# A graph layer and a one-expert-per-row transformer layer on one core: where the output projection, layer norm and gate run, and where the first gathers are issued

## The chip, the cores and the metric

One Trainium2 chip, one core of it. The metric is the device time of one execution in microseconds (us), the median of the runs. Five engines work side by side, each with its own instruction queue, and they wait for each other on semaphores: TensorE (PE in the profile), VectorE (DVE), ScalarE (ACT), GpSimd (POOL) and SyncE (SP), which issues most DMAs.

## The reference

```python
x = x + gnn(_layernorm(x), adj)
# gnn: relu(x @ w_self.T + s[:, None] * sum(w_neigh, 1)), s = adj @ x[:, 0]
x = x + ffn(_layernorm(x))
# ffn, on 2048 rows of 256, 8 heads of 32, 8 experts of 256 x 1024 x 256:
q, k, v = x @ Wq + bq, x @ Wk + bk, x @ Wv + bv
attn = softmax(q @ k.T / sqrt(32))                       # per head
h = _layernorm(x + (attn @ v) @ Wo + bo) * ln_g + ln_b
probs = softmax(h @ gate_W + gate_b)
idx, gw = argmax(probs), max(probs)
out = (gelu(h @ W1[idx] + b1[idx]) @ W2[idx] + b2[idx]) * gw
```

## The kernel before

The program has four stages, each a block of its own. A block ends for all engines together: the next one begins when every engine has issued its last instruction of this one.

**Projection** (`phase_project`, from line 65) does the graph layer and makes Q, K (as two float16 halves, to DRAM) and V (float32, in `v_all`). The normed rows go to DRAM as `xn2`.

**Attention** (`phase_attend`, from line 463) runs 32 units. Unit u is head u // 4 and row group c = u % 4 of 512 query rows. A unit has 16 steps j, one for each tile of 128 keys. At each step TensorE makes the scores (line 685, "energy" below), ScalarE the exponential into `p_ring` (line 731), and TensorE a piece of the maxima for the unit two ahead (line 624), which VectorE reduces (line 748). After each four steps come the products with V (`values`, line 642), after each eight the sums of the probabilities (`sums`, line 655), whose pairs GpSimd adds first (line 601). At j == 8 `turn_maxima` and `over_column_tiles` run for the neighbouring units, and VectorE normalises (lines 772, 776). SyncE stores the result in the scratch `ot` (line 560). `p_ring` holds three groups of four steps, and the scores have two PSUM buffers, so TensorE is at most two steps ahead of ScalarE. In units 30 and 31 there are no pieces of maxima left to make.

One of 32 pieces of the expert weights is prepared in each unit, in one buffer `stage`: SyncE loads it (512 KB), GpSimd scales it (line 593), ScalarE rounds it to float16 (line 722) and GpSimd takes the remainder (line 609). Ahead of unit 0 SyncE issues, in this order, the first K and Q loads, weight piece 0, the row of maxima of unit 0 (line 554) and the eight loads of the routing weights (lines 806 to 813); TensorE makes the maxima of units 0 and 1.

**Routing** (`phase_route`, from line 818) has two parts. The first works on the 16 tiles of 128 rows in four groups: load `ot` and `xn2`, add the bias on GpSimd (line 910), multiply with Wo (`project`, line 1063), add on VectorE (line 947), layer norm (statistics, `variance`, `centre`, then `scale_shift`, whose reciprocal root is the GpSimd power of line 902), store to `hx`, transpose (line 1072), copy on ScalarE (line 1119) and multiply with the gate weights (line 1079). `project` and the transpose have two PSUM banks each, the copy two buffers. The second part makes the softmax, the argmax and the sorting of rows by expert into 23 slots of 128 from the logits (lines 987 to 1047). Its constants are made on GpSimd (lines 914 to 927) between the row groups. The gate weight of every row, `gw`, is stored as 2048 single elements (line 893). The indices for the gather, `from_row`, come near the end (line 1036), before the expert of each slot (lines 1038 to 1047).

**Experts** (`phase_experts`, from line 1127) works on the slots. GpSimd gathers the rows of a slot from `hx` with an indirect DMA (line 1183), five slots ahead; the first five wait at the start of the block for all stores to `hx`. SyncE copies the weights of the slot's expert within SBUF (line 1173, two times 512 KB), two slots ahead, after it has read the expert's number.

## Time and profile before

| | us |
|---|---|
| median of 3 runs | 870.03 (869.27 to 870.7) |
| profiled execution, its own time | 867.81 |
| span of its trace | 866.1 |
| TensorE busy | 747.4 (86%) |
| GpSimd busy | 528.6 (61%) |
| VectorE busy | 566.3 (65%) |
| ScalarE busy | 463.3 (53%) |
| mean granted TensorE clock | 0.936 of full |

The span runs from the first to the last instruction. The profiled execution's own time is 1.7 us longer than its span, and the median of the runs is 2.2 us above that execution. Busy times are of overlapping engines and do not add up to the span. A granted clock of 1.00 is 2.4 GHz, 0.50 is 1.2 GHz.

### The profile page before, as it was taken

The page shows a single profiled execution, that of the slowest core. Times are in us where ns is not written, and L with a number is a line of the kernel's source. Part 1 is how long each engine was busy: PE and PEld are TensorE (multiplying, and loading weights), DVE is VectorE, ACT ScalarE, POOL GpSimd, SP SyncE. Part 2 cuts the span into 40 slices and gives each one's busy share as a digit, 9 for nine tenths or more (in the row PEclk, how much of TensorE's full clock was granted, in tenths as well). Part 3 has the DMA queues.
Part 4 walks back from the last instruction along what each step waited for, and adds up shares of the span by engine and source line. Part 5 has one row for each costly group of instructions (what it writes and reads, how often), then busy time and mean ns, then how long its engine had stood idle before and what let it go on. Part 6 is the DMA issues. An engine that isn't in the chain of part 4 may idle for free. (4 is left out here: it accounts for less than half of the span.)

```text
span 866.1 us, 14545 instructions
## 1 busy us (share of the span) xinstructions
PE 747.4 (86%) x5083; PEld 336.7 (39%) x5083; DVE 566.3 (65%) x919; ACT 463.3 (53%) x935; POOL 528.6 (61%) x380
## 2 busy tenths in 40 slices
PE   3699848999999999999999999999756836999996
PEld 1477611222222222222222222222115636988885
DVE  5999338767777677776777767777016653656553
ACT  1577503666766667666666667666720104444442
POOL 2278732778878788787887878878845211333332
PEclk9699976999999999999999999999968758999998
DMA  9786432211212112121111211211116226676660
GB/s 332 310 273 218 139 108 37 80 33 36 80 33 66 50 36 80 33 63 53 35 63 51 60 37 53 63 33 51 32 49 207 67 46 242 240 262 240 234 248 17
DMA packets 64695, 95.07 MB, mean 110 GB/s; under 512 B 11884, under 2 KB 51760, under 8 KB 62448
## 3 DMA queue, kind: packets, MB, share of 16 engines
q1 hardware_dynamic: 61680, 86.00, 30.0%
q0 software_dynamic: 2944, 8.14, 3.3%
q8 instruction: 42, 0.69, 0.3%
q14 instruction: 29, 0.24, 0.1%
HBM read 55.24 MB, written 15.61 MB: 82 GB/s over the span
## 5 line engine op out<-in xcount | busy, mean ns | idle before, releaser
L731 ACT ACTIVATE p_ring<-ps_e 128x512 f32<-128x512 f32 x512 | 285.3, 600 | 186.1 <-PE ps_e L685 183.9
L748 DVE TENSOR_REDUCE max_part<-ps_m 128x1 f32<-128x1024 f32 x256 | 308.8, 1219 | 115.5 <-PE ps_m L624 114.3
L601 POOL TENSOR_TENSOR pair_sum<-p_ring 128x1024 f32<-128x1024 f32 x128 | 298.6, 2352 | 112.9 <-PE ps_d L655 94.4
L685 PE MATMUL ps_e<-q_st,k_st 98*128 98x512 f16 x512 | 197.2, 387 | 22.2 <-ACT p_ring L731 15.1
L624 PE MATMUL ps_m<-k_st,q_st 96*128 96x512 f16 x512 | 199.6, 397 | 10.9 <-DMA q_st<-qh_scratch 8.5
L685 PEld LDWEIGHTS ps_e<-q_st,k_st 98*128 98x128 f16 x512 | 48.9, 96 | 251.9 <-ACT p_ring L731 165.6
L642 PE MATMUL ps_o<-p_ring,v_all 128*32 128x512 f32 x1024 | 136.4, 605 | 1.0 <-ACT p_ring L731 1.0
L1276 ACT ACTIVATE hid<-ps_h,b_b 128x128 f32<-128x128 f32 x184 | 52.5, 370 | 71.5 <-DVE b_b L1294 49.9
L1189 POOL DMA_INDIRECT out<-out_b,to_row x23 | 25.4, 1105 | 94.2 <-DVE out_b L1318 92.6
L655 PE MATMUL ps_d<-pair_sum,ones_b 128*32 128x512 f32 x512 | 67.5, 599 | 2.3 <-POOL pair_sum L601 2.3
L624 PEld LDWEIGHTS ps_m<-k_st,q_st 96*128 96x128 f16 x512 | 49.8, 99 | 40.6 <-DVE max_part L748 13.6
L1214 PE MATMUL ps_h<-th,w1h_b 128*128 128x128 f16 x368 | 51.1, 221 | 6.4 <-DVE tl L1288 3.9
L1214 PE MATMUL ps_h<-tl,w1h_b 128*128 128x128 f16 x368 | 51.2, 221 | 0.0
L1214 PE MATMUL ps_h<-th,w1l_b 128*128 128x128 f16 x368 | 51.2, 221 | 0.0
L1220 PE MATMUL ps_y<-w2h,hid_l 128*128 x184 | 50.2, 273 | 0.0
L1220 PE MATMUL ps_y<-w2h,hid_h 128*128 x184 | 50.2, 273 | 0.0
L1220 PE MATMUL ps_y<-w2l,hid_h 128*128 x184 | 50.2, 273 | 0.0
L772 DVE RECIPROCAL inv<-ps_d 128x128 f32<-128x128 f32 x32 | 30.0, 936 | 25.0 <-PE ps_d L664 25.0
L642 PEld LDWEIGHTS ps_o<-p_ring,v_all 128*32 128x32 f32 x1024 | 20.1, 108 | 54.0 <-ACT p_ring L731 27.5
L1303 DVE TENSOR_SCALAR hid_h<-hid 128x512 f16<-128x512 f32 x46 | 19.5, 423 | 31.5 <-ACT hid L1276 30.3
L1183 POOL DMA_INDIRECT tok<-hx_scratch,from_row x23 | 22.6, 982 | 28.0 <-POOLq L818 21.3
L286 DVE CUSTOM_DVE_ANT_0 junk_v<-adj_b,xn 128x2048 f32<-128x2048 int32 x16 | 36.6, 2286 | 4.6 <-issue 4.0
(186 smaller groups left out, 982.8 us busy)
## 6 DMA issues: line engine op xcount, KB each, us to landing
adj_b<-in_adj SPq DMA_DIRECT2D x16, 1024.0 KB, 7.1
stage<-in_W SPq DMA_DIRECT2D x32, 512.0 KB, 4.0
w1h_b<-w1h SPq DMA_DIRECT2D x23, 512.0 KB
w1l_b<-w1l SPq DMA_DIRECT2D x23, 512.0 KB
k_st<-kh_scratch SPq DMA_DIRECT2D x24, 128.0 KB, 2.6
q_st<-qh_scratch SPq DMA_DIRECT2D x96, 32.0 KB, 2.4
x_all<-in_x SPq DMA_DIRECT2D x4, 512.0 KB, 5.7
kh_scratch<-qk SPq DMA_DIRECT2D x32, 64.0 KB, 3.3
```

The lines of the kernel that those rows point to most:

```text
L286: nc.vector.tensor_tensor_reduce(out=junk_v[:, :], in0=adj_b[:, t % RING, :], in1=xn0[:, :], scale=1.0, scalar=0.0, op0=ALU.mult, op1=ALU.add,
L601: nc.gpsimd.tensor_tensor(pair_sum[:, g % 2, :, :], tiles[:, 0:2, :], tiles[:, 2:4, :], ALU.add).then_inc(pairs_added, 1)
L624: m = nc.tensor.matmul(ps_m[j // 2 % 2][:, j % 2, :], q_st[0:QW, c, (j // NG) * P:(j // NG + 1) * P], k_st[0:QW, head % 2, (j % NG) * GW:( ...
L642: m = nc.tensor.matmul(ps_o[i * HD:(i + 1) * HD, :], v_all[:, KG * g + i, u // NG, :], p_ring[:, n % RING, i, :], start=g == 0, stop=g == ...
L655: m = nc.tensor.matmul(ps_d[i * HD:(i + 1) * HD, :], ones[:, :], pair_sum[:, i // 2, i % 2, :], start=half == 0, stop=half == 1, skip_grou ...
L685: nc.tensor.matmul(ps_e[j % 2][:, :], k_st[0:QM, head % 2, j * P:(j + 1) * P], q_st[0:QM, c, :], start=True, stop=True).then_inc(scores_do ...
L731: nc.scalar.activation(p_ring[:, n % RING, j % KG, :], ps_e[j % 2][:, :], ACT.Exp, scale=SCALE / MS).then_inc(probs_ready, 1)
L748: nc.vector.tensor_reduce(max_part[:, i:i + 1], ps_m[i % 2][:, :, :].rearrange("p a k -> p (a k)"), AX.X, ALU.max).then_inc(pair_max, 1)
L772: nc.vector.reciprocal(inv[:, :], ps_s[:, P:2 * P]).then_inc(inv_ready, 1)
L1214: return nc.tensor.matmul(ps_h[f // HALF][:, (f % HALF) * P:(f % HALF + 1) * P], w1_b[w][:, s % 2, kc, f * P:(f + 1) * P], x[:, s % 2, kc ...
L1220: return nc.tensor.matmul(ps_y[s % 2][:, 0:D], hid16[x][:, s % KEPT, f * P:(f + 1) * P], T[w][:, bass.ds(e, 1), f, :].rearrange("p a d -> ...
L1276: last = nc.scalar.activation(hid[:, f, :], ps_h[half][:, (f % HALF) * P:(f % HALF + 1) * P], ACT.Gelu_apprx_tanh, bias=b1_b[:, s % 2, f:f ...
```

## The change

The first part of routing moves into the attention block. Weight pieces 0 to 2 are prepared before unit 0, and SyncE issues pieces 1, 2 and 3 around the row of maxima and the routing weights, each behind the remainder of the piece before; ScalarE rounds these three before its first exponential, and GpSimd scales piece 3 before its first pair sum. So units 29 to 31 have no weight work. The bias bv @ Wo + bo is made in unit 0, and the first product with V waits for it. Row group 0 is projected in unit 30 (steps 2, 3, 6 and 7), group 1 in unit 31, group 2 after the last product with V, group 3 at the end; tiles 0 to 3 are transposed and gated in unit 31 (steps 10, 11, 14 and 15), the others behind it. There is one buffer each for the transpose and its copy, where there were two. Rows lie in buffers that are free by then (`stage`, a K buffer, the last part of `p_ring`), pieces of `ot` in the part of `v_all` of heads 0 to 3. The attention block ends when the four stores to `hx` have landed.

The routing block begins with the logits ready. GpSimd makes the constants at its start, waits for the stores to `hx`, `gw` among them, and for `from_row`, and issues the first five gathers. `from_row` is made first of what follows the inversion; `slot_w` comes after it instead of before the logits.

```diff
+        LATE = UNITS - 2
+        W_AHEAD = 3
...
+        ht_b = sb("ht_b", [P, KC, P])
...
+        last_ring = p_ring[:, (GROUPS * UNITS - 3) % RING, :, :].rearrange("p a q -> p (a q)")
+        rows_of = [buf.rearrange("p (t d) -> p t d", d=D) for buf in
+                   (stage[:, :], k_st[:, 0, :].bitcast(F32), last_ring[:, 0:GT * D], last_ring[:, GT * D:2 * GT * D])]
+        ps_wo, ps_ht, ps_gate = (ps_m[0][:, 0, 0:D], ps_m[0][:, 1, 0:D]), ps_m[1][:, 0, 0:D], ps_m[1][:, 1, 0:NT * E]
...
+            def load_rows(g):
+                if g == 0:
+                    sp.wait_ge(w_split, 4 * E)
+                elif g >= 2:
+                    sp.wait_ge(values_done, GROUPS * UNITS - 2)
+                    sp.wait_ge(pairs_added, GROUPS * UNITS - 2)
+                sp.dma_start(rows_of[g], dr["xn2"][g * GW:(g + 1) * GW, :].rearrange("(t p) d -> p t d", p=P)).then_inc(xr_in[g], 16)
+
+            def load_output(g):
+                sp.wait_ge(values_done, GROUPS * (UNITS - NG))
+                sp.wait_ge(o_stored, 16 * GT * (UNITS - NG + g + 1))
+                if g >= 2:
+                    sp.wait_ge(wo_done, GT * (g - 1))
+                for kc in range(KC):
+                    first = g % 2 * KC * GT + kc * GT
+                    sp.dma_start(v_all[:, first:first + GT, 0:D // 2 // HD, :].rearrange("p t h d -> p t (h d)"),
+                                 dr["ot"][g, :, kc * P:(kc + 1) * P, :].rearrange("t p q -> p t q")).then_inc(ot_in[g], 16)
+
+            def store_h(g):
+                sp.wait_ge(h_ready, GT * (g + 1))
+                sp.dma_start(dr["hx"][g * GW:(g + 1) * GW, 0:D].rearrange("(t p) d -> p t d", p=P),
+                             rows_of[g]).then_inc(h_stored, 16)
+
             load_k(0)
             for u in range(3):
                 load_q(u)
             load_weights(0)
+            load_weights(1)
             store_row(0)
+            load_weights(2)
             load_route_weights(sp, T, dr)
+            load_weights(3)
@@ -575,11 +623,24 @@
                     load_k(u // NG + 1)
                 if u + 1 < UNITS:
                     store_row(u + 1)
+                if u == LATE - 1:
+                    load_rows(0)
+                    load_rows(1)
                 if u:
                     store_output(u - 1)
-                if u + 1 < UNITS:
-                    load_weights(u + 1)
+                if u + 1 + W_AHEAD < UNITS:
+                    load_weights(u + 1 + W_AHEAD)
+                if u >= LATE - 1:
+                    load_output(u - LATE + 1)
+                if u == UNITS - 1:
+                    load_rows(2)
+                    load_rows(3)
+                    store_h(0)
             store_output(UNITS - 1)
+            load_output(NG - 1)
+            for g in range(1, NG):
+                store_h(g)
+            sp.wait_ge(h_stored, 16 * NG)
...
+            def add_bias(g):
+                pool.wait_ge(xr_in[g], 16)
+                if g == 0:
+                    pool.wait_ge(bias_ready, 1)
+                nc.gpsimd.tensor_tensor(rows_of[g], rows_of[g], rows["bo"][:, :].unsqueeze(1).to_broadcast([P, GT, D]),
+                                        ALU.add).then_inc(xr_ready, 1)
+
+            def rstd_of(g):
+                q = slice(g * GT, (g + 1) * GT)
+                pool.wait_ge(var_ready, g + 1)
+                nc.gpsimd.tensor_tensor(rstd[:, q], var[:, q], T["minus_half"][:, 0:GT], ALU.pow).then_inc(rstd_ready, 1)
+
+            for b in range(W_AHEAD):
+                scale_weights(b)
+                weights_lo(b)
+            scale_weights(W_AHEAD)
             for u in range(UNITS):
                 add_pairs(u, 0)
                 add_pairs(u, 1)
-                hi, lo = halves(u)
-                pool.wait_ge(w_hi, u + 1)
-                nc.gpsimd.tensor_tensor(lo, stage[:, :], hi, ALU.subtract).then_inc(w_split, 1)
+                if u + W_AHEAD < UNITS:
+                    weights_lo(u + W_AHEAD)
+                if u == LATE:
+                    rstd_of(0)
                 add_pairs(u, 2)
+                if u == UNITS - 1:
+                    add_bias(2)
                 add_pairs(u, 3)
-                if u + 1 < UNITS:
-                    scale_weights(u + 1)
+                if u + 1 + W_AHEAD < UNITS:
+                    scale_weights(u + 1 + W_AHEAD)
+                if u == LATE - 1:
+                    add_bias(0)
+                    add_bias(1)
+            rstd_of(1)
+            add_bias(3)
+            rstd_of(2)
+            rstd_of(3)
...
+                if n == 0:
+                    pe.wait_ge(bias_ready, 1)
...
+            def bias():
+                pe.wait_ge(w_in, 16 * N_ROUTE)
+                pe.wait_ge(bv_ready, 1)
+                for kc in range(KC):
+                    m = nc.tensor.matmul(ps_o[:, 0:D], ht_b[:, kc, :], wo[:, kc, :], start=kc == 0, stop=kc == KC - 1)
+                m.then_inc(bias_done, 1)
+
+            def project(t):
+                g, i = t // GT, t % GT
+                pe.wait_ge(ot_in[g], 16 * KC)
+                if t == 0:
+                    pe.wait_ge(pair_max, PAIRS * UNITS)
+                if t >= 2:
+                    pe.wait_ge(y_ready, t - 1)
+                for kc in range(KC):
+                    m = nc.tensor.matmul(ps_wo[t % 2], o_piece(g, kc, i), wo[:, kc, :], start=kc == 0, stop=kc == KC - 1)
+                m.then_inc(wo_done, 1)
+
+            def turn_row(t):
+                pe.wait_ge(h_ready, t + 1)
+                if t:
+                    pe.wait_ge(ht_ready, t)
+                for kc in range(KC):
+                    m = nc.tensor.transpose(ps_ht[:, kc * P:(kc + 1) * P], rows_of[t // GT][:, t % GT, kc * P:(kc + 1) * P],
+                                            ident[:, :])
+                m.then_inc(h_turned, 1)
+
+            def gate(t):
+                pe.wait_ge(ht_ready, t + 1)
+                for kc in range(KC):
+                    m = nc.tensor.matmul(ps_gate[:, t * E:(t + 1) * E], ht_b[:, kc, :], gate_w[:, kc, :],
+                                         start=kc == 0, stop=kc == KC - 1)
+                m.then_inc(gate_done, 1)
+
+            def turn_and_gate(t):
+                if t:
+                    gate(t - 1)
+                turn_row(t)
...
+                    if u == 0 and j == 3:
+                        bias()
+                    if u >= LATE and j in (2, 3, 6, 7):
+                        project(GT * (u - LATE) + (2, 3, 6, 7).index(j))
+                    if u == UNITS - 1 and j in (10, 11, 14, 15):
+                        turn_and_gate((10, 11, 14, 15).index(j))
             values(UNITS - 1, GROUPS - 1)
+            for t in range(2 * GT, 3 * GT):
+                project(t)
             sums(UNITS - 1, 1)
             over_column_tiles(UNITS - 1)
+            for t in range(GT, 3 * GT):
+                turn_and_gate(t)
+            for t in range(3 * GT, NT):
+                project(t)
+            for t in range(3 * GT, NT):
+                turn_and_gate(t)
+            gate(NT - 1)
...
+            def keep_turned(t):
+                act.wait_ge(h_turned, t + 1)
+                if t:
+                    act.wait_ge(gate_done, t)
+                else:
+                    act.wait_ge(bias_done, 1)
+                nc.scalar.activation(ht_b[:, :, :].rearrange("p a b -> p (a b)"), ps_ht, ACT.Copy).then_inc(ht_ready, 1)
+
+            for b in range(W_AHEAD):
+                weights_hi(b)
             for u in range(UNITS):
                 for j in range(NT):
                     n = GROUPS * u + j // KG
@@ -734,10 +891,15 @@
                         copy_values(u - 1)
                     if j == 6 and u:
                         copy_sums(u - 1)
-                    if j == 7:
-                        weights_hi(u)
+                    if j == 7 and u + W_AHEAD < UNITS:
+                        weights_hi(u + W_AHEAD)
+                    if u == UNITS - 1 and j in (11, 12, 15):
+                        keep_turned((11, 12, 15).index(j))
             copy_values(UNITS - 1)
+            keep_turned(3)
             copy_sums(UNITS - 1)
+            for t in range(GT, NT):
+                keep_turned(t)
...
+            def spread_bv():
+                dve.wait_ge(w_in, 16 * N_ROUTE)
+                nc.vector.tensor_copy(ht_b[:, :, :], bv_col[:, :].unsqueeze(2).to_broadcast([P, KC, P])).then_inc(bv_ready, 1)
+
+            def make_bias():
+                dve.wait_ge(bias_done, 1)
+                nc.vector.tensor_tensor(rows["bo"][:, :], ps_o[:, 0:D], rows["bo"][:, :], ALU.add).then_inc(bias_ready, 1)
...
+            def sum_rows(g):
+
+                dve.wait_ge(xr_ready, g + 1)
+                for t in range(g * GT, (g + 1) * GT):
+                    dve.wait_ge(wo_done, t + 1)
+                    nc.vector.tensor_tensor(rows_of[g][:, t % GT, :], ps_wo[t % 2], rows_of[g][:, t % GT, :],
+                                            ALU.add).then_inc(y_ready, 1)
+                    if t > g * GT:
+                        statistics(t - 1)
+                statistics((g + 1) * GT - 1)
+
+            def centre(g):
...
@@ -784,7 +989,13 @@
                 if u == 0:
                     make_row(0)
             for u in range(UNITS):
+                if u >= LATE:
+                    sum_rows(u - LATE)
                 for i in range(PAIRS):
+                    if u == 0 and i == 0:
+                        spread_bv()
+                    if u == 0 and i == 2:
+                        make_bias()
                     if u + 2 < UNITS:
                         reduce_pair(u + 2, i)
                     if i == 3 and u + 1 < UNITS:
@@ -793,7 +1004,21 @@
                         normalise(u - 1)
                 if u + 2 < UNITS:
                     join_maxima(u + 2)
+                if u >= LATE:
+                    centre(u - LATE)
+                if u == LATE:
+                    scale_shift(0)
+            sum_rows(2)
+            scale_shift(1)
             normalise(UNITS - 1)
+            centre(2)
+            scale_shift(2)
+            sum_rows(3)
+            centre(3)
+            scale_shift(3)
+            dve.wait_ge(gate_done, NT)
+            nc.vector.tensor_tensor(logits[:, :, :], ps_gate.rearrange("p (t e) -> p t e", e=E),
+                                    gate_b[:, :].unsqueeze(1).to_broadcast([P, NT, E]), ALU.add).then_inc(row_mv, 1)
...
-            rstd_of(NG - 1)
+            pool.wait_ge(h_stored, 16 * (NG + 1))
+            pool.wait_ge(rows_known, 1)
+            for s in range(AHEAD):
+                pool.indirect_dma_start(T["tok"][:, s, :], None, dr["hx"],
+                                        bass.IndirectOffsetOnAxis(ap=T["from_row"][:, s:s + 1], axis=0)).then_inc(
+                                            T["tok_in"][s], 16)
...
+            link(nc.vector.tensor_scalar(row_mid[:, :], iota["row"][:, :], -MID, None, ALU.add))
...
+            nc.vector.tensor_scalar(T["from_row"][:, :], ps_i[:, 0:SLOTS], 1.0, -1.0, ALU.max, ALU.add).then_inc(rows_known, 1)
...
+            link(nc.vector.tensor_scalar(slot_w[:, 0, :], iota["pack"][:, :], 0.0, 1.0, ALU.mult, ALU.add))
+            for n in range(1, PACK):
+                link(nc.vector.tensor_scalar(slot_w[:, 0, n:], slot_w[:, 0, n:], float(E), None, ALU.mult))
...
-            for s in range(AHEAD):
-                gather(s)
```

## Rows read from the trace of the kernel before

**Rows 1.** Windows, unit 31 and routing: length, busy PE, PEld, DVE, ACT, POOL, clock, DMA, GB/s.
```profile
619.50:634.30 14.80, 11.70 (x72) 2.63 (x72) 1.25 (x2) 10.87 (x20) 12.82 (x7) 1.00 0.12 39
...
645.00:697.30 52.30, 39.63 (x165) 32.15 (x165) 29.98 (x96) 6.19 (x17) 16.75 (x26) 0.73 0.46 141
```

**Rows 2.** Timeline, start of attention: start, us, engine, line, out<-in, count, idle before and releaser.
```profile
122.94 0.42 SPq L546 DMA_DIRECT2D stage<-in_W  x1
...
126.72 1.05 POOL L593 TENSOR_SCALAR stage<-stage 128x1024 f32<-128x1024 f32 x1 [5.57 <-DMA stage<-in_W]
...
138.33 0.57 SPq L813 DMA_DIRECT2D b_rows_t<-in_b  x1
...
142.31 0.60 ACT L731 ACTIVATE p_ring<-ps_e 128x512 f32<-128x512 f32 x1 [28.74 <-PE ps_e L685]
...
146.06 1.06 PE L642 MATMUL ps_o<-p_ring,v_all 128*32 128x512 f32 x8
...
148.45 1.06 ACT L722 ACTIVATE w1h<-stage 128x1024 f16<-128x1024 f32 x1
...
150.96 2.13 POOL L609 TENSOR_TENSOR w1l<-stage,w1h 128x1024 f16<-128x1024 f32 x1
```

**Rows 3.** DMA issues, whole span: tensors, queue, count, size, median us from issue to landing.
```profile
ot_scratch<-o_unit_t SPq DMA_DIRECT2D x128, 16.0 KB, 1.5
ot_b<-ot_scratch SPq DMA_DIRECT2D x8, 256.0 KB, 3.4
xr_all<-xn_scratch SPq DMA_DIRECT2D x4, 512.0 KB, 5.9
...
b_bc<-in_b SPq DMA_DIRECT2D x1, 1024.0 KB, 8.7
...
b_rows_t<-in_b SPq DMA_DIRECT2D x1, 32.0 KB, 5.0
...
hx_scratch<-gw SPq DMA_DIRECT2D x1, 8.0 KB, 9.5
```

**Rows 4.** Timeline, end of unit 30, start and end of unit 31.
```profile
615.43 1.83 SPq L560 DMA_DIRECT2D ot_scratch<-o_unit_t  x4
...
619.54 0.79 PE L685 MATMUL ps_e<-q_st,k_st 98*128 98x512 f16 x2 [0.56 <-ACT p_ring L731]
...
634.35 1.07 PE L642 MATMUL ps_o<-p_ring,v_all 128*32 128x512 f32 x8 [0.96 <-ACT p_ring L731]
```

**Rows 5.** Timeline, projection, transpose and gate of routing.
```profile
654.55 3.77 PE L1063 MATMUL ps_wo<-wo_t,ot_b 128*128 128x256 f32 x16 [1.88 <-DVE v_all L947]
...
676.35 0.44 PE L1072 MATMUL ps_ht<-ident,v_all 128*128 128x128 f32 x2 [1.63 <-DVE v_all L969]
...
676.62 0.51 PE L1079 MATMUL ps_gate<-gate_w_t,ht_b 128*128 128x8 f32 x4
676.82 0.38 ACT L1119 ACTIVATE ht_b<-ps_ht 128x256 f32<-128x256 f32 x1 [8.55 <-PE ps_ht L1072]
...
691.67 0.86 PE L1079 MATMUL ps_gate<-gate_w_t,ht_b 128*128 128x8 f32 x4
...
697.02 0.29 DVE L987 TENSOR_TENSOR logits<-ps_gate,gate_b_t 128x128 f32<-128x128 f32 x1 [2.94 <-PE ps_gate L1079]
```

**Rows 6.** Windows, constants of routing on GpSimd (columns as in rows 1).
```profile
679.10:682.00 2.90, 2.90 (x12) 2.63 (x13) 0.45 (x2) 0.51 (x2) 2.78 (x19) 0.50 0.33 99
```

**Rows 7.** Timeline, end of routing and first slot of the experts.
```profile
700.05 0.36 SPq L893 DMA_DIRECT2D hx_scratch<-gw  x1
...
707.63 0.18 DVE L1032 TENSOR_SCALAR spare<-ps_i 128x23 f32<-128x23 f32 x1 [0.23 <-PE ps_i L1110]
...
711.76 1.23 POOL L1183 DMA_INDIRECT tok<-hx_scratch,from_row  x1 [21.33 <-POOLq L818]
711.99 0.57 SPq L1173 DMA_DIRECT2D w1h_b<-w1h  x1
...
718.56 0.37 PE L1214 MATMUL ps_h<-th,w1h_b 128*128 128x128 f16 x2 [1.39 <-DVE tl L1288]
```

199 lines of the change are left out of this document (48 added, 151 removed).

## The prediction, made before the changed kernel was run

> **What bounds the kernel now.** I read the windows first, then the timeline of each place where the change puts or takes something, then the DMA landings. In the attention units TensorE hardly stops; its queue carries everything, and units 30 and 31 are shorter only because the maxima are gone. From the start of unit 31 to its last product with V it is 634.35 - 619.54 = 14.8 us [rows 4]; I take unit 30 as long. Routing is another matter: from 645.00 to 697.30 TensorE is busy 39.6 of 52.3 us, at a mean granted clock of 0.73, VectorE 30.0, ScalarE 6.2 [rows 1]. No engine is full; a chain of project, add, layer norm, transpose, copy, gate passes from one to the next. From the last product with V to the logits it takes 697.02 + 0.29 - 634.35 = 63.0 us [rows 4, 5]. That is what the change attacks. It pays for it in four other places. Since all four are on the chain, the answer is a difference of large numbers.
>
> **Start of attention: +6.0.** Three weight pieces now go through before the first exponential, one after the other, as there is one `stage`. A piece takes 126.72 - 122.94 = 3.8 (load) + 1.05 (scale) + 1.06 (round) + 2.13 (remainder) + 0.2 of hand-overs = 8.2 us [rows 2]. Remainder 1 is done at 122.9 + 2 x 8.2 = 139.4, and SyncE, which waits for it with piece 2, has the eight routing loads queued behind. ScalarE rounds piece 2 at 139.4 + 3.8 + 1.05 + 1.06 + 0.1 = 145.4 and can begin the exponentials then, before it was 142.31 [rows 2]: at least +3.1. Later still are the routing loads: the last was issued at 138.33, 3.4 us after the first; now about 142.8, landing 5.0 later [rows 2, 3], at 147.8. VectorE spreads bv only then (0.3), and TensorE, at step 3, makes the bias: one project's worth, 0.94 us at full clock (four in 3.77 [rows 5]), about 1.6 at half clock, to 149.9. VectorE has two reductions of 1.22 us to do before `make_bias` (0.42), so the bias is ready at 151.0. The first product with V waits for it; it was at 146.06 [rows 2]: +5.0. TensorE idled and starts this stretch at half clock, another 1 us. I take 6.0, bounds 3.1 and 8. GpSimd scales piece 3 (loaded from 147.7, scaled by 152.6) before its first pair sum, 7 us later than before; the sums need it at step 13, near 159, so this hides. The K, Q and row loads behind SyncE's waits are needed only in unit 1.
>
> **Units 30 and 31: +8.2.** Four projections add 4 x 0.94 = 3.8 us to TensorE per unit. TensorE is busy 11.7 of 14.8 us of such a unit [rows 1], most of the rest in waits for ScalarE, and laying the steps out with a product of 0.9, sums of 1.0 and scores of 0.22 us, most of the addition falls into those waits: +0.8 in unit 30. But the first projection needs group 0 of `ot`. In the unit before, the stores of the output are issued until 2.3 us ahead of the next unit (615.43 + 1.83 against 619.54 [rows 4]). Now two row loads of 512 KB, each in flight 5.9 us at the median [rows 3], are issued before these stores. The stores land in 1.5 without such company and the pieces in 3.4 more [rows 3]; with 1.5 us of company they are there about 4.9 us into unit 30, and step 2 is reached at 1.9. This is +3.0, bounds 0 and 4. Unit 31 has the same with the load of group 1 and no row loads (+0.8), and the four transposes and gates at steps 10 to 15, where TensorE waits each time for ScalarE's copy: +3.6. The sum is 3.8 + 4.4 = 8.2. Below I allow 4.4 (no wait for loads), above 3.8 x 2 + 4 gates of 1 us without any hiding, 11.6. The end of weight work in units 29 to 31 frees ScalarE 1.06 us per unit [rows 2], which does not set the pace; I count nothing.
>
> **From the last product with V to the logits: 63.0 becomes 38.5, -24.5.** Laid out from that product (0): group 2's rows can be loaded only when `p_ring`'s part is free, land about 1.0, GpSimd adds the bias (2.35) ahead of the last pair sum (2.35), so the last sums start at 5.8. Sum, add-up, the layer norm's shift of group 1 in front, then normalise: 9.9. Group 3's output is stored, read back and there at 16.6. TensorE meanwhile gates tiles 4 to 11. With one buffer a tile costs a transpose 0.44, copy 0.38, gate 0.51 in series, 1.33 us at full clock [rows 5]; at half the gate is 0.86 [rows 5], and the tile 1.95. At full clock: 8.2 + 8 x 1.33 = 18.8; group 3 projected to 22.6; add, statistics, the power of 1.2, first shifted row 26.1; four tiles 31.6, logits 32.0. At half clock the same steps give 45.8. The clock of this stretch was 0.73, nearly half-way [rows 1], and the new one has shorter waits; I take 38.5, ends 32.0 and 45.8. The store of group 3 to `hx`, for which the block now waits, lands by then.
>
> **Second part of routing: +2.4.** The constants took GpSimd 2.8 us between other work [rows 6]; now they are made while VectorE does three operations like that of the logits (0.29 each [rows 5]) and waits. With 0.4 for the new block boundary this is 0.4 + 2.9 - 0.9. `slot_w` was made while VectorE waited for the gate; behind the inversion its 1.6 us are again under a cover, GpSimd's gathers. The move of `row_mid` falls into the wait for the counts. Bounds 1.5 and 3.
>
> **First gathers: +4.6.** They need `from_row`, which comes at 707.8 by the old clock [rows 7], but also `gw`, whose store was issued at 700.05, 7.6 us before the inversion's 707.63, and took 9.5 us [rows 3, 7]: 709.6. So the first gather moves from 711.76 to about 710.5, not to 708.7. It was not what the experts waited for by much, and its price is large: five gathers keep GpSimd 5 x 1.23 = 6.2 us [rows 7], inside a block that cannot end without it. The block ends at 716.9 instead of 710.8, and SyncE issues the first copy of expert weights 1.2 us behind that, 718.1 instead of 711.99. Before, the first product came 6.6 us after that issue, held by the tokens [rows 7]; now the weights, 1 MB with only the last gathers beside them, hold it for about 4.7 after issue plus the `gw` slack of 0.4: 723.2 against 718.56. Bounds +2.5 (weights there in 3 us) and +7 (in 6.6).
>
> **Sum.** 6.0 + 8.2 - 24.5 + 2.4 + 4.6 = -3.3 on a span of 866.1, or on the execution's own 867.81. The median before is 870.03; the same difference gives **866.7**.
>
> **Rivals.** (1) The overlap is nearly free: group 0 is loaded in time and the clock stays full, so 5.0 + 5.2 - 31.0 + 2.4 + 4.6 = -13.8, 856.2. For it: there are 12.7 us of TensorE idle time in the old routing [rows 1]. Against it: 12 tiles in series with one buffer. (2) Slower: the new end runs at half clock throughout. Place: everything behind the last product with V. Price: 45.8 in place of 38.5, so -17.2, and the sum +4.0, 874.0. It is slower by over 0.2% once this stretch exceeds 43.5 us (21.2 of costs less 1.7 leaves a gain of 19.5). For it: TensorE stood at 0.50 while it transposed and gated at 679 to 682 [rows 6], and each tile now has a wait for ScalarE. Against it: the projections and the eight tiles run with waits of half a microsecond. (3) The gathers do not begin earlier at all: the 1 MB load of b2, 8.7 us to landing [rows 3], is issued at the start of the new block, 4.7 us before the store of `gw`, and if the store's 2048 elements start behind it, `gw` lands up to 3 to 4 us later, the gathers start after 711.76 by the old clock, and everything of the experts with them: 866.7 + 3.0 = 869.7, no change.
> By the Trainium skill, "DMA: Bandwidth & Descriptors", section on queues, rings and completion order, descriptors of one issuing queue are taken in ring order on each DMA engine, and this rule speaks for rival 3; no row here shows `gw` behind b2. With strict order the sum is the 869.7 above, with free interleaving 866.7.
>
> **How the numbers follow.** The forecast has 0.48, rival 1 0.18, rival 2 0.20, rival 3 0.14. A change of 0.2% (1.7 us) is what a measurement of this kernel can tell. Of the forecast's own range, 862.5 to 870.5, about two thirds is below 868.3: 0.33; with rival 1 and a rest of rival 3 faster is 0.55. Same: 0.14 of the forecast, most of rival 3: 0.22. Slower 0.23. The range to hold 8 in 10 reaches from rival 1 to rival 2: 856 to 874. The bounds all at one end (3.1 + 4.4 - 31.0 + 1.5 + 2.5 = -19.5, and 8 + 11.6 - 17.2 + 3 + 7 = +12.4) go beyond it on both sides.
>
> **What would show it.** The first product with V about 5 us later against the maxima of unit 0; TensorE in unit 30 waiting for the DMA of `ot` before its first projection; units 30 and 31 together near 37.8 us against 29.6; the logits 38 us after the last product with V, and the granted clock there; VectorE waiting for GpSimd's constants; the first copy of expert weights behind the fifth gather, and the first product of the experts held by that copy instead of by the tokens. The prediction is wrong if that first product is not later than 11 us after the inversion, or if the end stretch is below 32 or above 45.8 us.

## The result: 876.9 us, slower by 0.9%

| | before | after |
|---|---|---|
| median, us | 870.07 | 876.85 (873.68 to 880.87, 6 runs) |
| ratio, 95% interval | | 1.0087 (1.0052 to 1.0121) |
| profiled execution, span | 866.1 | 872.0 |
| mean granted TensorE clock | 0.936 | 0.932 |
| TensorE, VectorE, GpSimd busy | 747.4, 566.3, 528.6 | 747.1, 566.1, 528.6 |

The work of these three engines is the same to within 0.3 us (ScalarE's went from 463.3 to 464.3); only its places changed. The time lies 2.9 us above the predicted range. The two traces, cut at the prediction's own milestones:

| stretch | before | after | change | predicted |
|---|---|---|---|---|
| start of the span to first product with V | 146.06 | 152.24 | +6.2 | +6.0 |
| unit 30 | 14.60 | 20.83 | +6.2 | +3.8 |
| unit 31 to its last product with V | 14.81 | 19.64 | +4.8 | +4.4 |
| last product with V to logits | 63.0 | 39.3 | -23.7 | -24.5 |
| logits to inversion | 10.3 | 12.7 | +2.3 | +2.4 |
| inversion to first expert product | 10.93 | 15.99 | +5.1 | +4.6 |
| **sum so far** | 718.56 | 719.57 | **+1.0** | **-3.3** |
| first expert product to the end | 147.5 | 152.4 | **+4.9** | nothing |

Between the first product with V and unit 30 both took 458.9 us. The sum is made of unrounded times. The traced execution of after is the fastest of its six (873.68 us, 3.2 below the median), so the table adds up to +5.9 where the medians differ by 6.8.

Timeline of after, in order: start of attention, unit 30, last stretch, routing, first slot of the experts. Columns are start, length, engine, line, output and input, shape and count, and in brackets the idle time before it and who ended it.

```profile
144.36 1.06 ACT L869 ACTIVATE w2h<-stage 128x1024 f16<-128x1024 f32 x1 [7.41 <-POOL stage L654]
145.32 1.06 ACT L888 ACTIVATE p_ring<-ps_e 128x512 f32<-128x512 f32 x2
148.12 0.29 DVE L942 COPY ht_b<-bv_col_t 128x256 f32<-128x256 f32 x1 [4.72 <-DMA b_rows_t<-in_b]
148.56 2.05 PE L766 MATMUL ps_o<-wo_t,ht_b 128*128 128x256 f32 x4 [0.72 <-DVE ht_b L942]
152.24 1.06 PE L735 MATMUL ps_o<-p_ring,v_all 128*32 128x512 f32 x8
...
606.60 0.44 SPq L591 DMA_DIRECT2D stage<-xn_scratch  x1
607.08 0.51 SPq L591 DMA_DIRECT2D k_st<-xn_scratch  x1
607.63 1.89 SPq L582 DMA_DIRECT2D ot_scratch<-o_unit_t  x4
612.75 0.93 SPq L600 DMA_DIRECT2D v_all<-ot_scratch  x2
616.50 2.08 PE L777 MATMUL ps_m<-wo_t,v_all 128*128 128x256 f32 x4 [3.25 <-DMA v_all<-ot_scratch]
618.79 1.56 PE L777 MATMUL ps_m<-wo_t,v_all 128*128 128x256 f32 x4
...
665.47 0.67 PE L785 MATMUL ps_m<-ident,k_st 128*128 128x128 f32 x2
666.61 1.02 PE L792 MATMUL ps_m<-gate_w_t,ht_b 128*128 128x8 f32 x4 [0.47 <-ACT ht_b L877]
667.48 0.67 PE L785 MATMUL ps_m<-ident,p_ring 128*128 128x128 f32 x2
...
694.08 0.29 DVE L1125 TENSOR_TENSOR eq<-eq,iota_f_e 128x128 f32<-128x128 f32 x1 [2.03 <-POOL iota_f_pack L1107]
...
703.58 0.18 DVE L1164 TENSOR_SCALAR from_row<-ps_i 128x23 uint32<-128x23 f32 x1 [0.22 <-PE ps_i L1198]
704.74 1.23 POOL L1111 DMA_INDIRECT tok<-hx_scratch,from_row  x1 [10.77 <-DMA hx_scratch<-gw]
715.18 0.58 SPq L1254 DMA_DIRECT2D w1h_b<-w1h  x1
719.57 0.40 PE L1290 MATMUL ps_h<-th,w1h_b 128*128 128x128 f16 x2 [4.68 <-DMA w1l_b<-w1l]
```

The first five rows answer [rows 2]: exponentials from 145.32, where they began at 142.31, then the wait for the routing loads, the bias at half clock, the product at 152.24. The next six answer [rows 4]: the row loads ahead of the stores, the load of `ot` behind them, and TensorE waiting 3.25 us for it, after which four products take 2.08 us. The gate rows answer [rows 5]: a tile every 2.01 us, each with 0.47 us of waiting for ScalarE's copy. The last four answer [rows 7]: the first gather 1.2 us after the inversion, before 4.1; but the first copy of weights 11.6 us after it, before 4.4.

Windows of after and before: last product with V to logits, logits to inversion, first expert product to the end (before: the first and the third of these). Columns: length, busy PE, PEld, DVE, ACT, POOL, granted clock, DMA share, GB/s.

```profile
651.61:690.92 39.31, 28.27 (x133) 20.17 (x132) 18.03 (x49) 6.07 (x15) 10.31 (x6) 0.75 0.29 82
690.92:703.58 12.66, 4.43 (x35) 3.29 (x35) 8.82 (x41) 0.53 (x2) 2.70 (x18) 0.50 0.33 83
719.57:872.00 152.43, 132.92 (x1700) 123.34 (x1700) 79.72 (x182) 59.54 (x207) 42.93 (x41) 0.96 0.54 197
```
```profile
634.35:697.31 62.96, 43.71 (x189) 32.73 (x189) 31.24 (x98) 7.39 (x19) 20.08 (x28) 0.70 0.39 118
718.56:866.10 147.54, 131.30 (x1700) 121.91 (x1700) 79.81 (x183) 59.53 (x207) 42.97 (x41) 0.97 0.58 208
```

The last row of each fence is the step that the prediction did not have: the same 1700 matmuls take 4.9 us more, of which TensorE is busy for only 1.6. The chain of waits of after says where (start, length, what; "issue" is time in which an engine waits for nothing that the profile shows):

```profile
737.38 0.50 DVE out_b L1394
737.88 0.02 issue
737.91 0.03 POOLq L1267
737.93 3.69 issue
741.62 1.03 POOL out L1267
742.65 0.31 issue
742.96 5.11 DMA tok<-hx_scratch,from_row
748.07 0.04 issue
748.11 0.69 PE ps_t L1285 x2
748.80 2.56 PE ps_y L1296 x12
751.36 2.18 PE ps_h L1290 x24
753.54 1.32 PE ps_y L1296 x12
```

VectorE has the rows of slot 0 at 737.88. GpSimd's scatter, for which the profile shows no other wait, starts 3.7 us later; before, the same step took 0.9 us:

```profile
736.38 0.48 DVE L1318 SCALAR_TENSOR_TENSOR out_b<-y_b_d,tok 128x256 f32<-128x256 f32 x1
737.75 1.08 POOL L1189 DMA_INDIRECT out<-out_b,to_row  x1 [19.75 <-DVE out_b L1318]
```

In after, GpSimd issues the gather of slot 5 only behind the scatter, so its tokens come at 748.07, TensorE waits 4.5 us for them and starts again at half clock: 12 products take 2.56 us instead of 1.32. From here on two explanations stood against each other. A: the price lies in the gathers, which hold the end of the block. B: something delays GpSimd's first scatter that has to do with its place in GpSimd's stream of instructions, that is, with how many instructions stand ahead of it in its queue. They turned out to be two prices, added.

### The profile page after: what moved, and what is told of

It is laid out like the page before. It is cut to its first block and busy times, and to the rows that moved or that the text cites. A ratio compares the mean times of both kernels' runs of the same rounds, so it can differ in the third digit from the quotient of the medians.

```text
span 872.0 us, 14557 instructions
## 1 busy us (share of the span) xinstructions
PE 747.1 (86%) x5083; PEld 336.3 (39%) x5083; DVE 566.1 (65%) x919; ACT 464.3 (53%) x935; POOL 528.6 (61%) x380
## 5 line engine op out<-in xcount | busy, mean ns | idle before, releaser
L715 PEld LDWEIGHTS ps_m<-k_st,q_st 96*128 96x128 f16 x512 | 49.9, 100 | 40.6 <-DVE max_part L910 13.2
L654 POOL TENSOR_SCALAR stage<-stage 128x1024 f32<-128x1024 f32 x32 | 33.3, 1042 | 17.5 <-DMA stage<-in_W 17.5
L1379 DVE TENSOR_SCALAR hid_h<-hid 128x512 f16<-128x512 f32 x46 | 19.5, 424 | 36.0 <-ACT hid L1352 34.8
L667 POOL TENSOR_TENSOR w1l<-stage,w1h 128x1024 f16<-128x1024 f32 x16 | 34.0, 2128 | 2.3 <-ACT w1h L869 2.3
```

The source lines that it names most:

```text
L715: m = nc.tensor.matmul(ps_m[j // 2 % 2][:, j % 2, :], q_st[0:QW, c, (j // NG) * P:(j // NG + 1) * P], k_st[0:QW, head % 2, (j % NG) * GW:( ...
```

## The experiments

Times below are medians, ratios are against the kernel before on the same chip. "After" stands for 876.85.

**a1: the first gathers back at the start of the expert stage.**

```diff
# routing, GpSimd
-            for s in range(AHEAD):
-                pool.indirect_dma_start(T["tok"][:, s, :], ... T["from_row"] ...)
# experts, GpSimd
+            for s in range(AHEAD):
+                gather(s)
```

> The changed kernel with the first five gathers issued at the start of the experts block again; all else as changed. Theory A (the gathers hold the end of the routing block, and what follows in the experts is a consequence of them): the first product of the experts comes 11 us after the inversion instead of 16.0, and the first scatter starts 0.9 us after its rows instead of 3.7, so the tokens of slot 5 come in time: 5 + 4.9 = about 10 us less than the changed kernel, 867. Theory B (the late first scatter has to do with where GpSimd's instructions lie, not with the gathers): 5 us less, 872, unless the position happens to move.

868.68 us, ratio 1.0008 (0.9987 to 1.0029): no difference from before, 8 us below after. First product 12.7 us after the inversion (after 16.0), experts 146.1 us (after 152.4), first scatter on time. So all that the change lost is gone with this one edit, which takes away the early gathers and also moves the scatter in GpSimd's stream; what is left of the change (projection, layer norm and gate inside the units) neither wins nor loses. The 11 us that the expectation had for the first product were not reached: the kernel before has 10.9. `slot_w`, 1.6 us of VectorE, now lies behind the inversion with no gathers to cover it, and the first copy of weights is issued 5.9 us after the inversion instead of 4.4.

**a2: the same gathers moved into routing, on the kernel before, nothing else.**

> The kernel before with one part of the change alone: GpSimd issues the first five gathers in the routing block, and the gather indices are made first behind the inversion (the tokens lie where the rows of h were, which is free by then). Theory A: the first product of the experts 4 to 5 us later than before and a late first scatter on top, 10 us slower than before, 880. Theory B: 4 to 5 us slower, 875. A third view, that the first gathers are a gain by themselves: faster than before by 1 to 3 us.

877.95 us, ratio 1.0104 (1.0069 to 1.0139). The move alone costs 9 us: first product 16.4 us after the inversion, +5.4, and the first scatter 4.2 us after the start of its rows' operation, before 1.4. Both effects of after are there without any of the rest.

**a3: after, with the two row loads behind the output's store and the load of `ot`.**

```diff
-                if u == LATE - 1:
-                    load_rows(0)
-                    load_rows(1)
                 if u:
                     store_output(u - 1)
...
                 if u >= LATE - 1:
                     load_output(u - LATE + 1)
+                if u == LATE - 1:
+                    load_rows(0)
+                    load_rows(1)
```

> The changed kernel with the row loads of groups 0 and 1 issued behind the store and the load of the output of group 0 in unit 29 instead of ahead of them. If the wait of 3.25 us before the first projection is due to the 1 MB of row loads ahead in the queue, it falls to about 1.2 us, the projections of tiles 0 and 1 run at full clock (1.0 us instead of 2.1 and 1.6), and the kernel is 3 to 4 us faster than the changed one. If the wait is store and load latency alone, it stays at 3 us and nothing changes. A risk: GpSimd gets the rows later and the third projection waits for the sums.

875.20 us, ratio 1.0068 (1.0046 to 1.0091). In the trace the first projection waits 0.97 us instead of 3.25 and runs at full clock, and the two units are 3.0 us shorter:

```profile
615.11 1.13 PE L777 MATMUL ps_m<-wo_t,v_all 128*128 128x256 f32 x4 [0.97 <-DMA v_all<-ot_scratch]
616.30 1.03 PE L777 MATMUL ps_m<-wo_t,v_all 128*128 128x256 f32 x4
620.67 1.10 PE L777 MATMUL ps_m<-wo_t,v_all 128*128 128x256 f32 x4 [0.74 <-DVE stage L957]
```

The first four products took 2.08 us there at half clock, the next four 1.56. So the wait's 3.25 us is only part of its price: 2.3 of it go, and 1.5 of the clock, less a new wait of 0.74. The medians show less of it (1.6 us, where 3 to 4 were expected) and their intervals overlap: that the units gain is shown, how much of it reaches the end is not. This execution had 43.6 us in the last stretch, at a granted clock of 0.65, where after's had 39.3 at 0.75. That is not the edit: seven kernels share the code of this stretch (after, a1, a3, a4, b2, c1, c7), and their traces have 39.3, 42.9, 43.6, 40.5, 43.1, 41.6 and 41.6 us. After's is the shortest of them.

**a4: after, with 32 one-column fills of an unused tile on GpSimd ahead of the gathers** (the tile's own line is left out).

```diff
+            for n in range(32):
+                nc.gpsimd.memset(pool_fill[:, n:n + 1], 0.0)
             pool.wait_ge(h_stored, 16 * (NG + 1))
```

> The changed kernel with 32 one-column fills on GpSimd behind the constants, in a stretch where it waits 10 us for the store of gw; they cost nothing by their time and move all later instructions of GpSimd by 32 places. Theory B (position in the instruction stream): the first scatter starts 0.9 us after its rows instead of 3.7, the wait for the tokens of slot 5 shrinks, and the kernel is 4 to 5 us faster than the changed one, or the late start moves to another gather or scatter. Theory A, or any cause in the gathers or the long idle time: no change, the first scatter again about 3.7 us late.

870.82 us, ratio 1.0025 (1.0002 to 1.0048): 6 us faster by adding work. The first scatter is on time and waits for its rows by name:

```profile
738.52 0.48 DVE L1397 SCALAR_TENSOR_TENSOR out_b<-y_b_d,tok 128x256 f32<-128x256 f32 x1
739.90 1.08 POOL L1270 DMA_INDIRECT out<-out_b,to_row  x1 [27.98 <-DVE out_b L1397]
```

The first product still comes 16.1 us after the inversion. B is right for the scatter, A for the time ahead of the first product.

**b4: a2 with the same fills.** It takes the scatter's share out of a2 and leaves the gathers' price by itself.

> The kernel before with the first gathers alone moved into routing (as in a2), and with 32 one-column fills of an unused tile on GpSimd ahead of them. Theory B (the late first scatter depends on where GpSimd's instruction stream stands): the scatter starts within 1 us of its rows again, and 4 to 5 us of the 9 that the gathers alone cost are gone: 873.5 us. What stays, about 5 us, is the price of gathers that hold the end of the block. Rival: the late scatter has to do with the gathers' place among the transfers, and nothing changes: 878 us.

872.74 us, ratio 1.0049 (1.0021 to 1.0078), 5.2 below a2; first product 16.0 us after the inversion, before 10.9. In the kernel before, five gathers moved into routing cost 5 us and a late scatter the other 4 to 5. In the changed kernel the gathers' part is smaller: a1 and a4 both have the scatter on time, and a4's first product comes 3.3 us later after the inversion (16.1 against 12.7), its median lies 2.1 us higher. The 1.8 us between before's 10.9 and a1's 12.7 are in the main `slot_w`, which the gathers cover in a4.

**c1 and c7: after with 32 and with 64 fills, but at the start of attention**, some 620 us ahead of the scatter (121.3 against 742.5 in c1; the 570 of the expectation is too small). For 64 it is the same edit with another count.

> The changed kernel with the same 32 one-column fills, but at GpSimd's start of attention, 570 us before the scatter, where they cost nothing (GpSimd waits for the first weight piece there). Theory B: only the position in the instruction stream counts, so this does as well as the fills in routing did: first scatter under 1 us after its rows, 871 us. Rival: it was the pause or the activity just before the gathers that helped, and far ahead they do nothing: 877 us with the scatter 3.7 us late.

> The changed kernel with 64 fills ahead of attention instead of 32. Theory B, with late places far apart (the instruction queue brings packets of 8 KB): the scatter is still on time at 64, 870.5 us. Rival: late places are close together or the effect has no order, and the scatter is late again: 875 us or more.

870.43 us, 1.0031 (1.0000 to 1.0063), and 871.46 us, 1.0042 (1.0020 to 1.0064); the scatter on time in both. What the fills do when they run has no part in it; only that they are ahead in the stream.

**c6: the kernel before with 32 fills at the start of attention.**

> The kernel before with 32 one-column fills of an unused tile ahead of GpSimd's work of attention; no part of the change. Theory B says that the position in GpSimd's instruction stream decides, so a shift can also harm a kernel that had no trouble: the first scatter starts either within 1 us of its rows (867.8 us, no change) or 3 to 4 us late (872 us); which one cannot be said ahead, since the distance to the next late place is not known. If fills themselves were good for the time, it would be below 866.

867.71 us, ratio 0.9999 (0.9975 to 1.0023), the scatter on time. Fills by themselves neither help nor harm.

**b2: after, with the eight routing loads right behind the first weight piece.**

```diff
             load_weights(0)
+            load_route_weights(sp, T, dr)
             load_weights(1)
             store_row(0)
             load_weights(2)
-            load_route_weights(sp, T, dr)
             load_weights(3)
```

> The changed kernel, with the eight routing loads issued right behind the first weight piece instead of behind the third. Theory: the late start of attention is the wait for these loads (landed at 148.1 us), then the spread of bv and the bias at half clock; now they are issued about 8 to 16 us earlier, the bias is ready before the first exponentials and only the late exponentials remain of the 6.2 us: the first product with V 3 us earlier than in the changed kernel, 873.5 us or a little above (3 us less than the changed kernel's 876.8). Rival: SyncE's other loads behind them, weight pieces 1 and 2, come later by what the routing loads take, the exponentials start later, and nothing is won.

876.25 us, ratio 1.0108 (1.0078 to 1.0139): nothing to be measured, where 3 us were expected.

```profile
145.05 1.07 ACT L888 ACTIVATE p_ring<-ps_e 128x512 f32<-128x512 f32 x2
147.37 1.91 PE L766 MATMUL ps_o<-wo_t,ht_b 128*128 128x256 f32 x4
150.88 1.06 PE L735 MATMUL ps_o<-p_ring,v_all 128*32 128x512 f32 x8
```

The product with V comes 1.4 us earlier, not 3. The row of the bias has no wait any more; it has its place at step 3 in TensorE's queue, behind scores that wait for exponentials, and these begin at 145.05, behind the third weight piece. The larger part of the 6.2 us at the start belongs to the weight pieces and the bias's place, the wait for the loads was 1.4 of it. The medians cannot show 1.4 us here: this trace's last stretch is one of the long ones, 43.1 us.

**b3b: after, with two turned-row buffers (and two places in PSUM) for the tiles behind the last unit.**

```diff
-                if t:
+                if 0 < t <= GT:
                     gate(t - 1)
                 turn_row(t)
+                if t > GT:
+                    gate(t - 1)
...
```

> The changed kernel, with two turned-row buffers (and two PSUM places) for the tiles gated behind the last unit, so that the transposes of a tile run before the gate of the tile before. Theory: transpose, copy and gate in series cost 1.36 us a tile at full clock and 2.01 at half; with two buffers ScalarE's copy (0.38 and the hand-over) lies beside TensorE's work, 0.4 us off each of 8 tiles behind the last unit, of which the stretch to group 3's projection gains about 3 us if the gates and not group 3's rows hold it: 874 us. Rival: the sum of the last two units' output and the reload of group 3 hold the stretch, or the higher load of TensorE is taken back by the clock: within 1 us of the changed kernel.

871.68 us, ratio 1.0043 (1.0016 to 1.0071), 5 us below after. At half clock a tile now takes 1.18 us instead of 2.01:

```profile
665.50 0.67 PE L792 MATMUL ps_m<-ident,k_st 128*128 128x128 f32 x2
665.96 0.86 PE L799 MATMUL ps_m<-gate_w_t,ht_b 128*128 128x8 f32 x4
666.68 0.67 PE L792 MATMUL ps_e<-ident,k_st 128*128 128x128 f32 x2
```

Its last stretch is 37.5 us, shorter than in all seven kernels with after's code there (39.3 to 43.6, the middle one 41.6); against that middle it is 4 us, which goes with the 5 us of the medians. The gates did hold group 3's projection, but not by much in itself: it begins 21.5 us after the last product with V instead of 22.4 and then waits for the load of `ot`.

**c2: all that helped, together.** After, with the edits of a1, a3, b2 and b3b, and in routing the expert numbers made first, so that VectorE waits for one constant and for the others later:

```diff
+            nc.gpsimd.iota(iota_i["e"][:, :], [[1, E]], base=-E, channel_multiplier=0).then_inc(ids_made, 1)
+            pool.wait_ge(ids_made, 1)
+            nc.gpsimd.tensor_copy(iota["e"][:, :], iota_i["e"][:, :]).then_inc(ids_made, 1)
             nc.gpsimd.memset(ones[:, :], 1.0).then_inc(consts, 1)
...
-            dve.wait_ge(consts, N_CONST)
+            dve.wait_ge(ids_made, 2)
```

> The parts that won or did no harm put together: the changed kernel with the first gathers back at the start of the expert stage, the two row loads behind the output's store and load, the routing loads behind the first weight piece, two turned-row buffers, and in routing the expert numbers (the one constant that the first operations need) made first, the other constants waited for later. By the terms measured so far, from the median before of 867.8: gathers back +0.9, rows 3.1 less in the units, routing loads 1.3 less, two buffers 1.8 less in the last stretch, constants about 2 less: 860.5 us, faster than both kernels. Rival: what is saved in front of it is given back by the granted clock in the last stretch, as in the profile of the run with the rows behind (43.6 us there instead of 39.3): 866 us, no change against before.

857.37 us, ratio 0.9881 (0.9851 to 0.9911): faster than both kernels, by 11 and by 19.5 us, and 3 us better than expected. The rival, that the clock takes back in the last stretch what was saved ahead of it, did not come: that stretch is 35.8 us here, and 35.2 to 39.3 in the seven kernels below that share its code. The constants bring 0.7 us from logits to inversion (11.9 against 12.7) where 2 were expected. The overlap that the change makes is worth 1.2% once its two mistakes (row loads ahead of stores, gathers ahead of the block's end) and its single buffer are gone; how the 11 us divide among the five edits is shown for none of them alone but the gathers and the buffers.

**c8: c2 with one gather, that of slot 0, in routing.**

> The combined kernel (c2) with one gather, that of slot 0, in routing and the other four at the start of the expert stage. Theory A says that the early gathers cost time because all five keep the block open and the expert weights' copies behind it: one gather ends about 2.5 us after the inversion, before VectorE's last routing operation (4.2 us after it), so it holds nothing, and slot 0's tokens are in the chip when the stage begins. Then the first expert product waits for the weights, 8 to 9 us after the first copy's issue less what the tokens held: 10.5 to 12 us after the inversion instead of 13.5, and 855.5 us instead of 857.4. Rival: what costs is the gather inside routing itself (its wait for the store of gw, GpSimd busy at the block's end): 14 us or more after the inversion, 858 us or more. If the first scatter is late again (3.7 us after its rows), its position in the stream has hit, and the time is judged by the first product alone.

863.68 us, ratio 0.9934 (0.9907 to 0.9961). By the first product, as the expectation said it must be judged: 13.1 us after the inversion, c2 has 13.5, and the kernels with c2's gathers below have 12.7 to 13.2. Both sides of the expectation missed, the 10.5 to 12 of theory A and the 14 or more of its rival: one early gather costs nothing there (the first copy of weights is issued 6.1 us after the inversion, c2 has 5.9), and wins nothing.

```profile
702.93 0.66 PE L1306 MATMUL ps_t<-ident,tok 128*128 128x128 f32 x2 [5.19 <-PEq L1053]
710.90 0.40 PE L1311 MATMUL ps_h<-th,w1h_b 128*128 128x128 f16 x2 [7.31 <-DMA w1l_b<-w1l]
```

Slot 0's tokens are turned at 702.93, and then TensorE waits 7.3 us for the weights. These are there 7.0 us after their issue (703.89) with four gathers beside them, and 4.4 us after it in after, where nothing runs beside them. Tokens early buy nothing, since the weights are the next thing that is late. They were so already in the kernel before, whose weight load for the first expert product names them:

```profile
718.53 0.14 PEld L1214 LDWEIGHTS ps_h<-th,w1h_b 128*128 128x128 f16 x2 [1.76 <-DMA w1l_b<-w1l]
```

And the scatter is late again, 4.4 us after the start of its rows' operation: 6 us.

**c11: c8 with 32 fills at the start of attention.**

> The kernel with one gather in routing (c8) and 32 fills. Position theory: the scatter is on time, and the 6 us of c8 over c2 go back: 857 us, first expert product 13.1 us after the inversion as in c8, held by the low half of the weights. Rival (the one early gather is itself what makes the scatter late): 863.7 us as c8.

856.72 us, ratio 0.9863 (0.9829 to 0.9897): the scatter is on time, c8's 7 us are gone, and what is left is not to be told from c2.

**c9 and c10: c2 with 8 and with 24 fills.** So far each late scatter was in a kernel with a gather in routing. These two and the next three have none.

> The combined kernel (c2), all gathers in the expert stage, with 8 one-column fills ahead of GpSimd's work of attention. In all kernels so far an instruction packet is fetched either 2.2 to 2.6 us ahead of a late first scatter, or 0.3 to 0.7 us behind one that is on time, or not near it. In c2 the packet comes 0.5 us behind the scatter, so the code that it brings lies right behind the scatter's. If position alone decides, 8 instructions more push the scatter itself over that edge: it is 3.7 us late, and the time is 862 to 864 us instead of 857.4, with fewer instructions ahead of the expert stage than the fills that cured a4. Rival: only kernels with gathers in routing are hit; c9 stays at 857.4.

> The same with 24 fills. If position alone decides and the edge is narrow, 24 are past it: on time, 857 to 858 us; if the late stretch is wide (the code between the wait and the first scatter is more than 24 instructions long), it is late as with 8 fills, 862 to 864 us. Rival (gathers in routing are needed): 857.4 us.

858.12 us (ratio 0.9877, 0.9845 to 0.9910) and 858.25 us (0.9873, 0.9839 to 0.9908), both on time. The expectation missed for 8 fills: no place in the stream was hit. But of the two instruction packets that c2 has at 728.7 and 728.8, just behind its scatter, one was at 703.5 with 8 fills, ahead of the gathers. An edge between two packets may thus have passed over the scatter in between.

**c12: c2 with 2, 4 and 6 fills.**

> The combined kernel (c2) with 2 fills ahead of GpSimd's work of attention. Position theory: with 0 fills the packet comes behind the scatter, with 8 ahead of the gathers; somewhere from 2 to 6 it falls between the scatter's wait and the scatter, which is then 3.7 us after its rows instead of 1.3 to 1.4, with a time near 863 us. For 2 fills alone the chance is about one in three. Rival (late only with gathers in routing): 1.3 to 1.4 us and 857 to 858 us.

> The same with 4 fills. Position theory: late in at least one of the three kernels with 2, 4 and 6 fills. Rival: none is late.

> The same with 6 fills. Position theory: late in at least one of the three kernels with 2, 4 and 6 fills. Rival: none is late, and the cause needs the gathers in routing beside the position.

862.48, 857.59 and 858.31 us (ratios 0.9925, 0.9874 to 0.9976; 0.9855, 0.9807 to 0.9902; 0.9863, 0.9815 to 0.9911), from three, two and two executions; the fastest with 2 fills (860.73) lies above the slowest of the others (858.44). Timeline of the kernels with 2 fills and with 4, rows of slot 0 and first scatter:

```profile
726.78 0.48 DVE L1410 SCALAR_TENSOR_TENSOR out_b<-y_b_d,tok 128x256 f32<-128x256 f32 x1
731.15 1.03 POOL L1281 DMA_INDIRECT out<-out_b,to_row  x1 [23.08 <-issue]
```
```profile
727.32 0.48 DVE L1410 SCALAR_TENSOR_TENSOR out_b<-y_b_d,tok 128x256 f32<-128x256 f32 x1
728.69 1.08 POOL L1281 DMA_INDIRECT out<-out_b,to_row  x1 [20.16 <-DVE out_b L1410]
```

With 2 fills the scatter starts 4.4 us after the start of its rows' operation, with 0, 4, 6, 8 or 24 it is 1.4. Two fills of one column, 610 us ahead, cost 5 us. The three kernels differ in nothing but the number of fills and with it the width of the unused tile, and none has a gather in routing: so the place in the stream does it by itself, and the bad place is narrow. (That the tile's width, which can move the tiles laid out behind it, has no part in it was not tried by itself.) The DMA queues between the rows and the scatter, with 2 fills (727.26 to 731.15), then with 4 (727.32 to 728.69):

```profile
q1 hardware_dynamic: 179, 0.60, 39.5%
q14 instruction: 2, 0.02, 1.1%
```
```profile
q1 hardware_dynamic: 152, 0.56, 101.0%
```

The columns are packets, MB and share. In the late kernel two instruction packets of 8 KB fall into the gap; with 4 fills there is none in it. That holds in after, a3, b2, b3b, c8 and c12 with 2 fills, where the two packets start 1.9 to 2.2 us ahead of the late scatter; a2 has one there, 1.9 us ahead. In the kernels that are on time they come behind the scatter (c2 and a1 0.8 us) or, in b4 and c6, 4 to 5 us ahead of it (the 2.2 to 2.6 and 0.3 to 0.7 us of c9's expectation are not what the traces have). Counted from the end of the rows' operation, however, a packet starts about 1.7 us behind it in 18 of the 20 kernels, on time or late; only b4 and c6 have none there. So a packet near the scatter is not yet the sign of a late one. What differs is whether the scatter starts ahead of the packet (0.9 us after its rows) or only 1.9 to 2.2 us behind it. The Trainium skill says on "Advanced Engine Details and Errata", in the section on the ISA cache, that an engine's instruction cache has only two lines, each of 16 KB. The traces agree in kind: instructions come in few and large packets (29 of 8 KB on this queue in the span of after, 0.24 MB; those of the other instruction queue have 16 KB, 42 in 0.69 MB), and they come when the scatter is due, not ahead of it. That this fetch is what GpSimd waits for is the reading that all kernels here fit; no view names it as the releaser (the row says "issue").

## Why the prediction was wrong

It said 866.7 us and gave "faster" 0.55; it is 876.9, above the range. Step by step:

- **Start of attention**, +6.0 predicted, +6.2 measured. The path was as written (third weight piece, loads, bias at half clock), to 0.7 us at each step. The text has the routing loads as what sets the end of it; b2 shows that they are the smaller part: without their wait 4.8 of the 6.2 stay.
- **Units 30 and 31**, +8.2 predicted, +11.0 measured, inside the bounds. The term that was mis-sized is unit 30. Its wait was foreseen (+3.0, measured 3.25), but not that TensorE comes out of it at half clock: eight products take 3.6 us there and 2.2 in a3. Unit 31 was +4.4, measured +4.8.
- **Last product with V to logits**, -24.5 predicted, -23.7 measured, at the granted clock 0.75 of the window above. Rival 2, half clock throughout, did not come: 39.3 us against its 45.8. That the size agrees is in part luck: the other six kernels with this code have 40.5 to 43.6 us at granted clocks of 0.65 to 0.73, so that the traced one saves 1 to 4 us more than they do. (The old stretch varies as well: 60.0 to 64.3 us in before, a2, b4 and c6.)
- **Second part of routing**, +2.4, measured +2.3; the row that waits for `iota_f_pack` is the step.
- **First gathers**, +4.6, measured +5.1, by the foreseen way: five gathers, one every 1.25 us, hold the block, the weights' first copy 11.6 us after the inversion, and the first product then held by `w1l_b` as the prediction said (its 4.7 us for the weights were 4.4). One reading was half right: before, the first product was held not by the tokens alone, the weights came as late (the row at 718.53 above). Rival 3 did not come: the load of the bias table `b2` landed 4.7 us after its issue (before 8.7), which is when the store of `gw` was issued (4.75 us behind it), the store landed in 8.5 us (before 9.5), and the first gather came 1.2 us after the inversion. So the rule of the Trainium skill, "DMA: Bandwidth & Descriptors" (queues, rings and completion order), was not put to the test: nothing was left in front of the store.
- **The experts**, nothing predicted, +4.9 measured. This is the step that failed. The prediction's sum ended at the first expert product and took everything behind it as unchanged, since no instruction there had changed. Up to its end point it was off by 4.3 us, 2.4 of them in unit 30; this stretch brings 4.9 more. The last 1 of the 10.2 us between the medians and the forecast lies between the traced executions and the medians. The runs showed in its place a delay of GpSimd's first scatter by 3 us, set by where it stands in the instruction stream (c12, c1, a4), followed by TensorE's wait and a stretch at half clock.

Neither of the two signs that were to show the prediction wrong came (first product under 11 us after the inversion, last stretch outside 32 to 45.8); a test on the stage that was taken for unchanged was missing. Nor was the comparison made that a1 and c2 make: two of the terms, the +4.6 of the gathers and the row loads ahead of the stores, were costs with no gain against them in the sum itself.

## What to carry to other kernels

An indirect gather issued ahead of a block's end holds the block and all that waits behind it: five of them cost 5 us in the kernel before and 3.3 in the changed one, though the first began 3 us earlier. Where a stage whose instructions did not change takes longer, look for a wait of "issue" on the engine's first instruction after a long idle stretch and for instruction packets in that gap, and try a few fills ahead of it before blaming the schedule; a comparison of two kernels can have 5 us of this luck in it. And read a stretch in more than one trace of the same code before giving a gain to an edit: the one here varied by 4 us. A load put ahead of a store and its read-back costs the transfer's wait and the clock behind it.

## What the runs showed of the hardware

- The same scatter starts 0.9 us or 3.9 us after its rows (c12 with 4 fills and with 2), depending on fills 610 us earlier. Together with what follows, this is 4 to 6 us of an 860 us kernel.
- In 18 of 20 kernels an instruction packet of 8 KB starts about 1.7 us after the rows of slot 0 are ready, whether the scatter is on time or late.
- A pair of weight copies (2 x 512 KB within the chip) is there 4.4 us after its issue when nothing runs beside it, 7.0 us with four gathers beside it (c8).
- After a wait of 3.25 us TensorE's products ran at half clock (after, granted clock 0.50, 2.08 us for four), after one of 0.97 us at full (a3, granted clock 1.00, 1.13 us).
- One and the same stretch of code took 39.3 to 43.6 us in seven kernels, at granted clocks of 0.75 to 0.65.
- In after's last stretch VectorE's scale and shift of group 1 took 3.48 us while GpSimd added the bias of group 3 (658.28 to 660.63), and that of group 3 took 1.66 us with GpSimd idle. Why was not tried.
